# Layer-norm shift and scale: transposed on the chip into one table, instead of stored and gathered

## The diff under test

The table `modt` grows from [128, 2, 5] to [128, 4, 5, 8]: shift and scale of both layer norms, for all batches. In the prologue TensorE transposes the modulation rows of sections 0, 1, 3 and 4 (five small transposes of 8 x 128 a section) into PSUM, and VectorE copies them into the table. Sections 2 and 5 alone still go to DRAM. The rows are 640 wide now, with the last 64 columns repeated, and lie over `attn` instead of `v_sb`. The gathers are gone from all batches. ScalarE reads its bias and scale from the table at a column that is the batch's number, in the loops a register. On TensorE the product of section 2 now stands between the second and the third transposed chunk of batch 0, the transposes of section 3 stand ahead of the product for the output's bias, and those of section 4 ahead of the next projections.

```diff
@@ -172,7 +172,7 @@
     moments = lay.tile("moments", [P, NT, 2])
     rstd = lay.tile("rstd", [P, NT])
     eps_half = lay.tile("eps_half", [P, 2, NT])
-    modt = lay.tile("modt", [P, 2, NK])
+    modt = lay.tile("modt", [P, 4, NK, B])
     b1_sb = lay.tile("b1_sb", [P, NJ])
     small_at = lay.at
@@ -198,6 +198,7 @@
     v_end = lay.at
     wo_hi = lay.tile("wo_hi", [P, NK, D], F32R)
     wo_lo = lay.tile("wo_lo", [P, NK - 1, D], F32R)
+    attn_at = lay.at
     attn = lay.tile("attn", [P, NT, DP])
     xt = lay.tile("xt", [P, NT, DP])
     resid_tmp = lay.tile("resid_tmp", [P, D])
@@ -233,9 +234,10 @@
     bo_row = lay.tile("bo_row", [1, D])
     assert lay.at <= a_end <= nc.sbuf_usable_end, (lay.at, a_end)
     lay.at = v_at
-    mod_row = lay.tile("mod_row", [B, 2, D])
     adab_sb = lay.tile("adab_sb", [B, 6, D])
     assert lay.at <= v_end
+    lay.at = attn_at
+    mod_row = lay.tile("mod_row", [B, 2, DP])
     lay.at = weights_at
     w1_hi = lay.tile("w1_hi", [P, NK, E], F32R)
@@ -297,7 +299,9 @@
     s_cond = sem("s_cond")
     s_mod_full = sem("s_mod_full")
     s_mod_row = sem("s_mod_row")
-    s_mod_out = [sem(f"s_mod_out{i}") for i in range(2)]
+    s_mod_out = sem("s_mod_out")
+    s_modt_full = sem("s_modt_full")
+    s_modt = sem("s_modt")
     s_bo_full = sem("s_bo_full")
     s_bo_done = sem("s_bo_done")
     s_bo_out = sem("s_bo_out")
@@ -307,7 +311,6 @@
     mm_full = sem("mm_full")
     xn_in = sem("xn_in")
     xr_in = sem("xr_in")
-    modt_in = sem("modt_in")
     m2_in = sem("m2_in")
     c2_done = sem("c2_done")
     chain = sem("chain")
@@ -351,18 +354,9 @@
     a_over = sem("a_over")
     sems_b = {n: sem("b_" + n) for n in (
-        "raw w_hi w_lo mm_full xn_in xr_in modt_in m5_in chain var_done rstd_done c5_done"
+        "raw w_hi w_lo mm_full xn_in xr_in m5_in chain var_done rstd_done c5_done"
         " scaled xhat_done ztmp_done zhi_done z_done g_done hhi_done h_done m2_done yo_done"
         " o_add out").split()}
-
-    def gather_mod(eng, section, b, done):
-
-        src = mods[section:section + 2, b, :]
-        for n in range(2):
-            eng.dma_start(modt[:, n, 0:4], src[n, 0:4 * P].rearrange("(k p) -> p k", p=P)).then_inc(done, 16)
-        tail = src[:, 4 * P:D].rearrange("s (p o) -> p s o", o=1)
-        eng.dma_start(modt[0:TAIL, :, 4:5], tail).then_inc(done, 16)
-        eng.dma_start(modt[TAIL:P, :, 4:5], tail).then_inc(done, 16)
     def load_rows(eng, dst, src, done):
@@ -436,7 +430,6 @@
         def load_x1(b):
             for t in range(NT):
                 sp.dma_start(xn[:, t, 0:D], x1[b, t * P:(t + 1) * P, :]).then_inc(sems_b["xn_in"], 16)
-            gather_mod(sp, 3, b, sems_b["modt_in"])
 
         for s in dense_out:
@@ -458,11 +451,8 @@
         def next_section(s):
             sp.wait_ge(s_mod_row, 2 * s + 2)
-            sp.dma_start(mods[s], mod_row[:, s % 2, :]).then_inc(s_mod_out[s % 2], 16)
-            if s == 1:
-                for i in range(2):
-                    sp.wait_ge(s_mod_out[i], 16)
-                gather_mod(sp, 0, 0, modt_in)
+            if s in (2, 5):
+                sp.dma_start(mods[s], mod_row[:, s % 2, 0:D]).then_inc(s_mod_out, 16)
             if s + 2 < 6:
                 load_rows(sp, raw[s % 2], ada_w[:, (s + 2) * D:(s + 3) * D], s_ada[s % 2])
@@ -498,8 +488,6 @@
             if has_next:
                 sp.wait_ge(x1_out, b * 64 + 16)
                 load_x(b + 1, xn_in)
-                sp.wait_ge(y_done, b * NK + NK)
-                gather_mod(sp, 0, b + 1, modt_in)
             write_chunk(b, NC - 1)
             if not has_next:
@@ -624,8 +612,8 @@
             pool.wait_ge(s_const, 10 + i)
             pool.memset(f32(ks[i][96:3 * HD + 2, :, :]), 1.0).then_inc(s_const, 1)
         pool.wait_ge(s_const, 12)
-        for i in range(2):
-            pool.wait_ge(s_mod_out[i], 48)
+        pool.wait_ge(s_mod_out, 32)
+        pool.wait_ge(s_modt_full, 4)
         pool.memset(f32(v_sb[:, :, :, VW - 1:VW]), 1.0).then_inc(s_const, 1)
         pool.sem_inc(r_add, 1)
@@ -703,12 +691,12 @@
         def modulate(b, k, uses):
             act.wait_ge(mm_full, uses.full(("T", k)))
-            if k == 0:
-                act.wait_ge(modt_in, b * 64 + 64)
+            if isinstance(b, int) and b == 0 and k == 0:
+                act.wait_ge(s_modt, 2)
             if k >= 2:
                 act.wait_ge(y_done, b * NK + k - 1)
             act.activation(y_tmp[:, k % 2, :], mm[uses.bank(("T", k))][:, :], ACT.Identity,
-                           bias=modt[:, 0, k:k + 1], scale=modt[:, 1, k:k + 1]).then_inc(ytmp_done, 1)
+                           bias=modt[:, 0, k, bass.ds(b, 1)], scale=modt[:, 1, k, bass.ds(b, 1)]).then_inc(ytmp_done, 1)
             act.wait_ge(ytmp_done, b * NK + k + 1)
             act.activation(y_hi[:, k, :], y_tmp[:, k % 2, :], ACT.Copy).then_inc(yhi_done, 1)
@@ -754,14 +742,14 @@
         def modulate_b(b, k, full):
             act.wait_ge(sems_b["mm_full"], full)
-            if k == 0:
-                act.wait_ge(sems_b["modt_in"], b * 64 + 64)
+            if isinstance(b, int) and b == 0 and k == 0:
+                act.wait_ge(s_modt, 4)
             if k >= 2:
                 act.wait_ge(sems_b["z_done"], b * NK + k - 1)
             elif not (isinstance(b, int) and b == 0):
                 act.wait_ge(sems_b["h_done"], b * NJ + k - 1)
-            act.activation(g_f[:, k % 2, :], mm[T_BANK[k]][:, :], ACT.Identity, bias=modt[:, 0, k:k + 1],
-                           scale=modt[:, 1, k:k + 1]).then_inc(sems_b["ztmp_done"], 1)
+            act.activation(g_f[:, k % 2, :], mm[T_BANK[k]][:, :], ACT.Identity, bias=modt[:, 2, k, bass.ds(b, 1)],
+                           scale=modt[:, 3, k, bass.ds(b, 1)]).then_inc(sems_b["ztmp_done"], 1)
             act.wait_ge(sems_b["ztmp_done"], b * NK + k + 1)
             act.activation(z_hi[:, k, :], g_f[:, k % 2, :], ACT.Copy).then_inc(sems_b["zhi_done"], 1)
@@ -926,11 +914,23 @@
             n = 2 * s + half
             dve.wait_ge(s_mod_full, n + 1)
             if s >= 2 and half == 0:
-                dve.wait_ge(s_mod_out[s % 2], 16 * (s // 2))
+                if s == 4:
+                    dve.wait_ge(s_mod_out, 16)
+                else:
+                    dve.wait_ge(s_modt_full, (1, 2, 3)[(2, 3, 5).index(s)])
             cols = slice(half * HALF, (half + 1) * HALF)
             one = 1.0 if s in (1, 4) else 0.0
+            if half == 1 and s not in (2, 5):
+                dve.scalar_tensor_tensor(mod_row[:, s % 2, D:DP], scs[0:B, 1, HALF - TAIL:HALF], one,
+                                         adab_sb[:, s, 4 * P:D], ALU.add, ALU.add)
             dve.scalar_tensor_tensor(mod_row[:, s % 2, cols], scs[0:B, half, 0:HALF], one,
                                      adab_sb[:, s, cols], ALU.add, ALU.add).then_inc(s_mod_row, 1)
+
+        def mod_columns(n):
+
+            dve.wait_ge(s_modt_full, n + 1)
+            dve.tensor_copy(modt[:, n, :, :], sct[:, n % 2, 0:NK * B].rearrange("p (k b) -> p k b", b=B)
+                            ).then_inc(s_modt, 1)
         def weights_low(n):
             dst, hi, col = ((wqk_lo, wqk_hi, 0), (wqk_lo, wqk_hi, D), (wv_lo, wv_hi, 0), (wo_lo, wo_hi, 0))[n]
@@ -950,6 +950,8 @@
             moments_of(0, xt, xn_in, chain, var_done, t)
         mod_half(1, 0)
         mod_half(1, 1)
+        mod_columns(0)
+        mod_columns(1)
         for t in range(NT):
             normalise(0, xt, rstd_done, scaled, xhat_done, t)
         weights_low(0)
@@ -964,15 +966,18 @@
         weights_low(3)
         mod_half(3, 0)
         mod_half(3, 1)
+        mod_columns(2)
         dve.wait_ge(s_small, 80)
         for half in range(2):
             cols = slice(half * HALF, (half + 1) * HALF)
             dve.wait_ge(s_bo_full, half + 1)
             dve.tensor_tensor(bo_row[:, cols], pv[half][0:1, 0:HALF], bo_row[:, cols], ALU.add).then_inc(s_bo_done, 1)
-        for s in (4, 5):
-            mod_half(s, 0)
-            mod_half(s, 1)
+        mod_half(4, 0)
+        mod_half(4, 1)
+        mod_half(5, 0)
+        mod_half(5, 1)
+        mod_columns(3)
         for c in range(3, NC - 2):
             chunk_low(0, c, pro)
         dve.wait_ge(s_const, 13)
@@ -1269,19 +1274,35 @@
                                      start=(k == 0), stop=(k == NK - 1))
                 last.then_inc(s_mod_full, 1)
+        def section_columns(s):
+
+            n = (0, 1, 3, 4).index(s)
+            pe.wait_ge(s_mod_row, 2 * s + 2)
+            if n >= 2:
+                pe.wait_ge(s_modt, n - 1)
+            for k in range(NK):
+                last = pe.transpose(sct[:, n % 2, k * B:(k + 1) * B], mod_row[:, s % 2, k * P:(k + 1) * P],
+                                    ident[0:B, 0:B])
+            last.then_inc(s_modt_full, 1)
+
         pe.wait_ge(s_cond, 4)
         section(0)
         section(1)
         pro = Uses(0, PROLOGUE)
         pe.wait_ge(s_const, 7)
+        section_columns(0)
+        section_columns(1)
```

(8 more changed lines are left out.)

## The computation

```python
B, T, D = (8, 512, 576); H = 16; E = 4; EPS = 1e-06
def _modulate(x, shift, scale):
    return x * (1.0 + scale) + shift
...
mods = (jax.nn.silu(c) @ ada_w + ada_b)[:, None, :]
m0, m1, m2, m3, m4, m5 = jnp.split(mods, 6, axis=-1)
y = _modulate(_layer_norm(x), m0, m1)
x = x + m2 * _attention(y, qkv_w, qkv_b, out_w, out_b)   # 16 heads of 36
y = _modulate(_layer_norm(x), m3, m4)
y = jax.nn.gelu(y @ w1 + b1, approximate=True)
x = x + m5 * (y @ w2 + b2)
```

## Where the time went without the edit

| quantity | before |
|---|---|
| median of 3 runs | 2403.59 us (2400.38 to 2409.96) |
| span of the profiled execution | 2390.3 us (its own time is not recorded) |
| PE busy | 2213.0 us, 93% |
| DVE busy | 1213.3 us, 51% |
| ACT busy | 1091.9 us, 46% |
| POOL busy | 556.7 us, 23% |
| mean granted TensorE clock | 0.960 |
| ScalarE's wait for the gathers into `modt` (all readers of it) | 6.5 us, once |
| chain that ended last | PE 65%, issue 17%, DVE 7%, POOL 5%, ACT 3%, DMA 1% |

### Profiler output for the unedited kernel

The page is one execution under the profiler, slowest core; times in us unless marked ns, Lnnn a source line. Parts: engine busy times, 40 slices in busy tenths (PEclk is TensorE's granted clock), DMA queues, the critical chain, the costliest instruction groups (busy, mean ns, idle before and its releaser), DMA issues.

```text
span 2390.3 us, 35570 instructions
## 1 busy us (share of the span) xinstructions
PE 2213.0 (93%) x12220; PEld 1837.7 (77%) x12220; DVE 1213.3 (51%) x2004; ACT 1091.9 (46%) x1467; POOL 556.7 (23%) x416
## 2 busy tenths in 40 slices
PE   5879989989899899898998889999999999999998
PEld 2457867767777678677776568898989898989897
DVE  3477588586675875876767752322222222221211
ACT  2167476476574774764756743322232323232321
POOL 0033334234333343343333420110101010101010
PEclk8999999999999999999999669999999999999999
DMA  8423323333242323223324311110101010101010
GB/s 263 130 77 121 105 91 104 98 102 105 80 125 82 104 95 122 93 84 109 102 91 141 93 62 60 50 61 11 59 10 59 10 59 10 59 10 59 11 39 20
DMA packets 117975, 189.33 MB, mean 79 GB/s; under 512 B 33402, under 2 KB 33402, under 8 KB 117164
## 3 DMA queue, kind: packets, MB, share of 16 engines
q1 hardware_dynamic: 117812, 187.30, 24.3%
HBM read 129.99 MB, written 56.74 MB: 78 GB/s over the span
## 4 chain that ended last, share of the span: by engine, by line
PE 65%; issue 17%; DVE 7%; POOL 5%; ACT 3%; SPq 1%; DMA 1%; POOLq 0%; DVEq 0%; ACTq 0%
PE mm L1199 25%; PE pv L1499 9%; PE pv L1332 6%; PE scs L1502 5%; PE sct L1502 5%; PE scs L1246 3%; PE sct L1381 3%; PE pv L1343 2%; PE mm L1228 2%; POOL e_lo L637 2%; DVE xt L879 1%; DVE rowmax L907 1%; POOL pv_lo L645 1%; PE mm L1450 1%; POOL xt L661 1%
## 5 line engine op out<-in xcount | busy, mean ns | idle before, releaser
L1123 DVE TENSOR_TENSOR h_lo<-g_f,h_hi 128x512 fp32r<-128x512 f32 x144 | 106.0, 736 | 680.8 <-ACT h_hi L847 680.8
L844 ACT ACTIVATE g_f<-mm,b_sb 128x512 f32<-128x512 f32 x144 | 99.2, 689 | 674.2 <-PE mm L1199 674.1
L907 DVE TENSOR_REDUCE rowmax<-scs 128x1 f32<-128x512 f32 x512 | 340.1, 684 | 101.6 <-PE scs L1246 100.6
L1045 DVE TENSOR_TENSOR e_lo<-e_f,e_hi 128x1024 fp32r<-128x1024 f32 (+1 forms) x256 | 321.9, 1257 | 80.1 <-ACT e_hi L798 80.1
L787 ACT ACTIVATE e_f<-sct 128x1024 f32<-128x1024 f32 x256 | 261.4, 1021 | 149.9 <-PE sct L1381 149.2
L645 POOL TENSOR_TENSOR pv_lo<-pv_f,pv_hi 73x512 fp32r<-73x512 f32 x128 | 170.5, 1332 | 552.7 <-ACT pv_hi L752 552.7
L1199 PE MATMUL mm<-z_hi,w_hi 128*128 128x512 f32 x720 | 283.0, 393 | 7.1 <-DVE z_lo L1024 6.5
L1199 PE MATMUL mm<-z_lo,w_hi 128*128 128x512 f32 x720 | 281.9, 391 | 0.0
L1499 PE MATMUL pv<-w_piece,h_hi 128*128 128x256 f32 x1024 | 280.6, 281 | 0.4 <-DVE h_lo L1123 0.4
L798 ACT ACTIVATE e_hi<-e_f 128x1024 fp32r<-128x1024 f32 x256 | 270.8, 1058 | 7.1
L1246 PE MATMUL scs<-ks,qs 108*128 108x512 f32 x512 | 211.8, 441 | 55.2 <-DVE rowmax L907 55.2
(11 more groups left out here) (152 smaller groups left out, 4839.9 us busy)
## 6 DMA issues: line engine op xcount, KB each, us to landing
qk_scr<-dense SPq DMA_DIRECT2D x72, 512.0 KB, 2.8
qs<-qk_scr SPq DMA_DIRECT2D x192, 144.0 KB
ks<-qk_scr SPq DMA_DIRECT2D x192, 144.0 KB
xt<-in_x SPq DMA_DIRECT2D x64, 288.0 KB, 3.8
x<-xt SPq DMA_DIRECT2D x32, 288.0 KB, 2.2
raw_b<-in_w SPq DMA_DIRECT2D x8, 1152.0 KB, 5.3
xn<-x SPq DMA_DIRECT2D x32, 288.0 KB, 5.8
xr<-x SPq DMA_DIRECT2D x32, 288.0 KB, 5.5
```

What stands on the lines that cost most here:

```text
L907: dve.tensor_reduce(rowmax[:, t, q * HQ + i:q * HQ + i + 1], scs[:, tile % 2, :], AX_X, ALU.max).then_inc(scs_free, 1)
L1045: dve.tensor_tensor(e_lo[:, unit % 2, cols], e_f[:, unit % 2, cols], f32(e_hi[:, unit % 2, cols]), ALU.subtract).then_inc(elo_done, 1)
```

## A guess before measuring

TensorE, 93% busy, was taken to bound both stages. The prologue was to gain nothing (82 us against 81.5) and the loops to cost some 3 us more, giving 2404 us, range 2396 to 2412.

## Timing with the edit

New time over old: 1.0036, so close to no change.

The changed kernel takes 2410.34 us, median of 20 runs (2400.58 to 2423.21); the kernel before takes 2400.86 us, median of 20 runs (2391.24 to 2409.96). The ratio is 1.0036, with a 95% interval of 1.002 to 1.0051: 8.6 us slower (0.0036 x 2400.86; the two medians lie 9.5 us apart).

A forecast was written before the change was run, and what follows sets the result against it.

The forecast's parts named there:

- The wait for the gather goes: Prologue: ScalarE's idle 6.46 us before its first modulated chunk disappears; the chunk begins at about 31 us instead of 37.54.
- The projections start at about 43.5 us, 5 us earlier: Prologue, TensorE: projections at about 43.5 us instead of 48.52, after ten small transposes, two copies and section 2 between chunks.
- Section 3's row 5 us earlier, at about 64 us: Prologue: section 3's modulation row, which VectorE works towards, comes 5 us earlier, at about 64 us.
- The bias product no longer hides: Prologue, TensorE: section 3's transposes wait for its row ahead of the bias product, adding 1 us and 5.3 us after it.
- The prologue gains nothing: Prologue: from the row at 64 us, transposes, bias product and sections 4 and 5 end at 82 us, against 81.5 before.
- The loops pay about 3 us for the register's column: Stage B: ScalarE's register arithmetic for the batch's column costs at most 0.5 us a batch, some 3 us in all.
- the strongest way to a slower kernel: Loops: register arithmetic costs ScalarE about 0.2 us at each of 70 chunks, 14 us more, 2418 us; slower by over 0.5%: 0.10.

The follow-up runs named there:

- both orders: Changed kernel with section 2's product behind the five chunks and section 3's transposes behind the bias product: 2399.3 us, ratio 0.9992 to the kernel before.
- the 35 runs of one kernel: The kernel before, unchanged, run on one chip beside the four experiment kernels: median 2401.01 us (2392.31 to 2410.91).

## Looking back

### Why the prediction held in its range and was wrong in its sum

The main cause of the 8.6 us is the order of TensorE's program ahead of the loops, in two places. First, TensorE's products run here in the order of the program, and the change placed five tiny transposes, which need section 3's modulation row, ahead of a product that needs nothing of it, the product for the output's bias. That product used to run from 63.51 to 68.79 us while VectorE was still making the row; in the changed kernel it began at 71.40, and after 5.77 us of idleness it ran partly at the lower clock (mean 0.66, against 1.00) and took 7.71 us instead of 5.28. Second, section 2's product, moved between the second and the third transposed chunk, waited 4.81 us for its weights with the other three chunks behind it, and left only 0.9 us of the 6.46 that the missing gather had freed. All that followed was late: the next projection began at 89.90 us instead of 81.41, and the loop over the batches 9.7 us later (137.52 against 127.85).

With only a wait for that row put ahead of the bias product in the kernel before, its loop began 6.3 us later and it took 1.0018 of its time (1.0007 to 1.0028). With the transposes moved behind the bias product, section 2's product back behind the chunks, and the table kept, the loss was gone: 0.9992 (0.9975 to 1.0009). Either of the two moves alone leaves the loop 4.4 to 5.0 us later than before, and the kernel slower than before (1.0036 and 1.0023).

Point by point:

- **The wait for the gather goes: right.** ScalarE had waited 6.46 us for it once. The first modulated chunk began at 31.81 us; about 31 was forecast.
- **The projections start at about 43.5 us, 5 us earlier: wrong.** They began at 47.61, 0.9 us earlier. The step that failed is the one that named the new place of section 2's product between the chunks and did not price it. Its weights land only at 34.63 us, TensorE waits for them, and the product takes 7.38 us, with three of the five chunks behind it. With that product behind the chunks again the projections began at 44.31 us.
- **Section 3's row 5 us earlier, at about 64 us: wrong by 6.7 us.** It was written at 70.71. Of the 6.7 us, 4.1 are the gain at the projections that did not come, and 2.3 the projections themselves, 12.1 us instead of 9.8: they ran at a mean clock of 0.79 where they had 1.00, after a wait of 3.48 us. And even where the projections did begin at 44.31 us and at the full clock, the row came at 67.26: it is VectorE's, behind the low parts of two weights and behind ScalarE, and does not follow TensorE one for one.
- **The bias product no longer hides: right.** The forecast put this against the gain: the transposes wait for section 3's row, and the product for the output's bias waits behind them. It is the mechanism that the wait alone reproduced. The term was mis-sized: 5.3 us were entered, 7.71 measured, since the durations had been taken from a stretch at the full clock.
- **"The prologue gains nothing", the next projections at 82 us against 81.5: wrong.** They began at 89.90, 8.5 us later than before and 7.9 later than forecast. The two mis-sized terms make this up to within half a microsecond: 6.7 us on the row and 2.4 on the product, less some 0.8 on the transposes (2 us entered, 0.70 and 0.47 measured). By the loop the loss was 9.7: from 107 to 117 us the mean granted clock was 0.83 after the change and 1.00 before.
- **The loops pay about 3 us for the register's column: not seen.** TensorE's waits for the second layer norm's chain in stage B were 8.3 and 5.8 us in both kernels, and stage B took 960.5 us against 959.7. Stage A's length in the profiles runs from 1302.8 to 1316.8 us over six kernels, and the two without the table lie at 1302.8 and 1313.8; a cost of a few microseconds there would not show, but the kernel with the table and with both orders put back is not measurably slower than the one before.
- **The time.** 2404 us with a range of 2396 to 2412 holds 2410.34, and the change stays within half a per cent. But its own terms, 0.5 us in the prologue and at most some 3 in the loops, put on the 2403.59 us of the kernel before, give 2404 to 2407, and the change cost 8.6. The errors on the row and on the product pointed one way, and only the margin for the unknown took them in. That it did is luck in part: 8.6 us on top of 2403.59, a median of three runs, would be 2412.2, just outside; the median of 20 runs of the kernel before is 2400.86. The side named as the strongest way to a slower kernel, register arithmetic, was not the one that came.

What stays open: with the place of section 2's product alone undone the loop began 5.3 us earlier than in the changed kernel, and the time did not move (2410.22 against 2410.34 us); its interval, 1.0018 to 1.0054, just touches the 1.0018 that the loop's start would give. Open too is how much of the 8.6 us each of the two places costs: the wait alone cost the kernel before 4.3 us by the ratio (1.7 to 6.7) and 7.8 by the medians.

### What to carry to other kernels

Before a small operation is put into the program of an engine that works in order, look at what stands behind it and needs less: a wait moves everything behind it, and the price is the work that used to hide there, not the operation's own 0.5 to 0.7 us. When a wait is removed in one place, price the next thing in line by its own input's arrival, here weights at 34.63 us. And take the durations of what will now follow an idle stretch from rows that followed one.

### What the runs showed of the hardware that was not expected

- Twenty products of 288 columns took 5.28 us after continuous work, 6.55 us after 5.63 us of idleness, and, with five tiny transposes just ahead, 6.70 us after 7.95 us of idleness and 7.71 after 5.77. So the longer idleness did not cost more. Section 2's product took 6.29 us with its place alone undone and 7.37 with both orders, with the same instructions ahead of it and nearly the same waits (2.67, 0.21 and 1.86 us in the one, 2.87, 0.21 and 1.87 in the other): the time after a stretch with idleness differs by a microsecond with nothing in the program to explain it.
- 21536 fewer packets under 512 B (11866 instead of 33402) left the DMA queue's share unchanged, 24.4% against 24.3%.
- With its bias and scale at a column chosen by a register, ScalarE's instruction on a 128x512 tile took as long as before: 762 ns at the median with and without.
- Stage A, 16 heads over the batches, took 1302.8 to 1316.8 us in the profiled executions of six kernels, and the 35 runs of one kernel spread over 19 us. The longer runs have the lower mean granted clock: of the changed kernel's, 0.960 and 0.961 in the two of 2400.58 us and 0.946 in that of 2423.21. A difference of 9 us between two single profiles of this kernel means nothing without the stretch that it lies in.
